# Gated cross attention and a quantised feed-forward: the normalised tokens transposed before their scale is known

**Profiler page.** One profiled execution on the slowest core, in us unless ns is written; L12 is line 12 of the kernel. 1 busy time (PEld: TensorE's weight loads), 2 busy tenths in 40 slices (PEclk: granted clock), 3 DMA queues, 4 the chain that ended last, 5 costly groups with the idle time before them and its releaser, 6 DMA issues. The chain is left out here.

```text
span 593.4 us, 10965 instructions
## 1 busy us (share of the span) xinstructions
PE 521.7 (88%) x3921; PEld 455.7 (77%) x3921; DVE 409.6 (69%) x1077; ACT 297.6 (50%) x858; POOL 123.6 (21%) x137
## 2 busy tenths in 40 slices
PE   2999999999999999999999999998729999700798
PEld 2988889888988988988898898886618888500798
DVE  4779744754764584575567458658667988999894
ACT  3635532632543362254344335426424559987990
POOL 3001301220221121022013103212131019920000
PEclk9999999999999999999999999999958999955699
DMA  7922001101100110110011001005001000100042
GB/s 267 363 81 72 2 0 54 38 1 49 38 3 0 53 35 0 53 35 0 18 35 35 0 2 36 2 1 160 1 18 29 9 0 1 33 2 1 1 124 89
DMA packets 18478, 25.86 MB, mean 44 GB/s; under 512 B 1216, under 2 KB 15808, under 8 KB 18448
## 3 DMA queue, kind: packets, MB, share of 16 engines
q1 hardware_dynamic: 18192, 25.17, 12.8%
q0 software_dynamic: 256, 0.30, 0.2%
HBM read 21.27 MB, written 4.19 MB: 43 GB/s over the span
## 5 line engine op out<-in xcount | busy, mean ns | idle before, releaser
L805 ACT ACTIVATE probs<-bank,nmax 128x129 f32<-128x129 f32 x256 | 90.9, 368 | 117.9 <-DVE nmax L1133 117.7
L1552 POOL TENSOR_TENSOR probs<-probs,rinv 128x512 f32<-128x512 f32 x64 | 66.7, 1043 | 337.3 <-DVE rinv L1141 337.3
L608 PE MATMUL bank<-wv,ctxT 128*128 128x512 f32 x384 | 94.2, 397 | 0.0
L600 PE MATMUL bank<-ctxT,wk 128*128 128x256 f32 x672 | 88.9, 282 | 0.0
L600 PEld LDWEIGHTS bank<-ctxT,wk 128*128 128x128 f32 x672 | 83.6, 188 | 0.0
L608 PEld LDWEIGHTS bank<-wv,ctxT 128*128 128x128 f32 x384 | 70.5, 188 | 16.9 <-issue 1.2
L1145 DVE COPY pT<-bank 128x512 f32<-128x512 f32 x64 | 43.7, 683 | 20.7 <-PE bank L671 18.7
L786 ACT ACTIVATE oT<-bank 128x256 fp32r<-128x256 f32 x64 | 24.7, 386 | 59.9 <-PE bank L680 59.9
L600 PE MATMUL bank<-xnT,wq 128*128 128x256 f32 x336 | 54.7, 298 | 0.0
L805 ACT ACTIVATION_READ_ACCUMULATOR probs<-bank,nmax 128x1 f32 x256 | 52.0, 203 | 0.0
L600 PEld LDWEIGHTS bank<-xnT,wq 128*128 128x128 f32 x336 | 43.2, 188 | 7.2 <-issue 1.2
(11 more groups left out here) (170 smaller groups left out, 809.9 us busy)
## 6 DMA issues: line engine op xcount, KB each, us to landing
craw<-in_ctx SPq DMA_DIRECT2D x8, 512.0 KB, 3.3
stage<-in_L_xattn_Wkv SPq DMA_DIRECT2D x8, 512.0 KB, 11.5
xa<-in_x SPq DMA_DIRECT2D x8, 256.0 KB, 2.7
xr<-in_x SPq DMA_DIRECT2D x8, 256.0 KB, 2.8
x_scratch<-y SPq DMA_DIRECT2D x7, 256.0 KB, 2.1
x2all<-x_scratch SPq DMA_DIRECT2D x1, 1792.0 KB, 8.2
xres<-x_scratch SPq DMA_DIRECT2D x6, 256.0 KB, 2.9
out<-yout SPq DMA_DIRECT2D x6, 256.0 KB, 2.2
```

The costliest lines, as they stand in the source:

```text
L600: last = mm(bk[:, n * TG:(n + 1) * TG], wt[a][:, k, f], act_t[b][:, k, :], start=(k == 0 and i == 0), stop=(k == kk - 1 and i == len(TERMS ...
L608: last = mm(bk[:, :], ctxT[a][:, k, b * S:(b + 1) * S], wv[w][:, k, h * 512:(h + 1) * 512], start=(k == 0 and i == 0), stop=(k == KC - 1 a ...
L805: last = nc.scalar.activation(probs[:, c % 2, u, 0:NK], score_bank[c % 2][h][:, b * QW:b * QW + NK], ACT.Exp, bias=nmax[:, c % 2, u:u + 1] ...
L1552: G.tensor_tensor(probs[:, c % 2, :, 0:S], probs[:, c % 2, :, 0:S], rinv[:, c % 2, :].rearrange("p (u o) -> p u o", o=1).to_broadcast([P, ...
```

**Starting point.**

| | before |
|---|---|
| time, median of 3 | 596.36 us |
| the profiled execution: time, span | 595.47 us, 593.4 us |
| mean granted clock of TensorE | 0.951 of full |
| busy: PE, DVE, ACT, POOL | 521.7, 409.6, 297.6, 123.6 us |
| attention's last matmul ends | about 430.9 us |
| first gate matmul starts | 444.22 us |
| last copy of a gate unit starts | 482.57 us |
| matmuls of the up projection end | about 515 us |
| matmuls of the down projection start | about 553 us |

**Task.**

```python
def act_qdq(x):                              # one scale for the whole tensor
    qmax = 2.0 ** (ACT_BITS - 1) - 1.0       # ACT_BITS = 16
    scale = jnp.maximum(jnp.max(jnp.abs(x)) / qmax, 1e-12)
    return jnp.clip(jnp.round(x / scale), -qmax - 1.0, qmax) * scale
...
def _L0_ffn_ref(x, w_gate, w_up, w_down):
    x = act_qdq(x)
    up = act_qdq(x @ lpbq_dequant(w_up).T)
    gate = act_qdq(x @ lpbq_dequant(w_gate).T)
    sig = fixed_qdq_u16(jax.nn.sigmoid(gate))
    gate = act_qdq(gate * sig)
    o = act_qdq(gate * up)
    return o @ lpbq_dequant(w_down).T
...
x = x + jnp.tanh(g_xattn[0]) * _L0_xattn_ref(_layernorm(x), ctx_2048, ...)   # x is (16, 128, 256)
x = x + jnp.tanh(g_ffn[0]) * _L0_ffn_ref(_layernorm(x), ...)                 # w_gate, w_up: (768, 256)
```

**Modification.** Each pair of `x2all` is now normalised by ACT, without the scale (factor and offset of its row: those of the first 14 batches are worked out while attention's last matmuls run), and transposed by PE into a PSUM bank of its own. Pairs 0 to 6 are transposed before the scale is known, pair 7, which holds the last group, after the sixth gate unit. The scale is multiplied in when a bank is read into the 16-bit `xi`: by DVE for pairs 0 and 1, by ACT for the others. For pairs 2 to 7 ACT then writes a float copy and `xT[0]`, and POOL the remainder `xT[1]`; for pairs 0 and 1 DVE keeps the remainder. DVE takes the largest and the smallest values of two gate units with one instruction each, once both units are copied. The diff, cut:

```diff
-        xi = sb("xi", [P, 2, 2, D], I16)
         early = ExitStack()
         stack[0] = early
-        xf = sb("xf", [P, 2, 2, D])
+        xi = sb("xi", [P, 4, KD, TG], I16)
+        xnlast = sb("xnlast", [P, 2, D])
...
+        x_bank = [bank[i] for i in (2, 3, 4, 5, 1, 6, 7, 1)]
...
+                last_pair = t == NT // 2 - 1
+                pe.wait_ge(xn2_ready, t + 1)
+                if t == 5:
+                    pe.wait_ge(x2_ready, NG)
+                if last_pair:
+                    pe.wait_ge(xi_scalar, 3)
                 for k in range(KD):
                     for b in range(2):
-                        last = nc.tensor.transpose(unit_bank[t % 2][:, (2 * k + b) * P:(2 * k + b + 1) * P],
-                                                   xf[:, t % 2, b, k * P:(k + 1) * P], ident[:, :])
+                        src = xnlast[:, b, k * P:(k + 1) * P] if last_pair else x2all[:, 2 * t + b, k * P:(k + 1) * P]
+                        last = nc.tensor.transpose(x_bank[t][:, (2 * k + b) * P:(2 * k + b + 1) * P], src, ident[:, :])
                 last.then_inc(xt_done, 1)
 
+            for t in range(NT // 2 - 1):
+                x_transposes(t)
             global_max(0)
-            for t in range(2):
-                x_transposes(t)
             for m in range(2):
                 for tg in range(4):
                     for j in range(KI):
                         n = (m * 4 + tg) * KI + j
                         if m == 0 and j == 0:
-                            pe.wait_ge(xt_lo, 2 * tg + 2)
+                            if tg:
+                                pe.wait_ge(xt_lo_pool, 2 * tg)
+                            else:
+                                pe.wait_ge(xt_lo, 2)
+                        if n in (2, 3):
+                            pe.wait_ge(xi_scalar, n - 1)
...
-                        if m == 0 and tg == 0 and j in (1, 3):
-                            x_transposes(2 + j // 2)
                         if m == 1 and tg == 0 and j == 1:
                             global_max(1)
-                    if m == 0 and tg < 2:
-                        x_transposes(2 * tg + 4)
-                        x_transposes(2 * tg + 5)
+                    if m == 0 and tg == 0:
+                        x_transposes(NT // 2 - 1)
...
+            def x_normalise(t):
+                last_pair = t == NT // 2 - 1
+                if t == 0:
+                    act.wait_ge(x2all_in, 16)
+                if t == 0 or last_pair:
+                    act.wait_ge(xaffine, 2 if last_pair else 1)
+                for b in range(2):
+                    n = 2 * t + b
+                    last = nc.scalar.activation(xnlast[:, b, :] if last_pair else x2all[:, n, :], x2all[:, n, :],
+                                                ACT.Identity, bias=fa[:, 3, n:n + 1], scale=rs3[:, 0, n:n + 1])
+                last.then_inc(xn2_ready, 1)
+
+            root(0)
+            x_normalise(0)
+            root(1)
+            for t in range(1, 6):
+                x_normalise(t)
+            root(2)
+            x_normalise(6)
+            root(3)
+
+            def x_integers(t):
+                act.wait_ge(xt_done, t + 1)
+                if t in (4, 5):
+                    act.wait_ge(xt_lo, t - 3)
+                elif t > 5:
+                    act.wait_ge(xt_lo_pool, t - 5)
+                high(xi[:, t % 4, :, :], x_bank[t][:, :].rearrange("p (k s) -> p k s", k=KD),
+                     small[:, 5:6]).then_inc(xi_scalar, 1)
 
             def x_high(t):
-                act.wait_ge(xt_done, t + 1)
-                high(xT[0][:, :, t * TG:(t + 1) * TG],
-                     unit_bank[t % 2][:, :].rearrange("p (k s) -> p k s", k=KD)).then_inc(xt_hi, 1)
+                if t < 2:
+                    act.wait_ge(xi_vector, t + 1)
+                else:
+                    act.wait_ge(xi_scalar, t - 1)
+                    high(xfloat(t), xi[:, t % 4, :, :])
+                high(xT[0][:, :, t * TG:(t + 1) * TG], xi[:, t % 4, :, :]).then_inc(xt_hi, 1)
...
-            x_float(0)
-            for t in range(1, 3):
-                x_float(t)
-                x_high(t - 1)
-            x_float(3)
-            for tg in range(4):
-                for j in range(KI):
-                    gu(0, tg * KI + j)
-                    if tg == 0 and j in (1, 3):
-                        x_high(2 + j // 2)
-                    if tg < 2 and j in (2, 4):
-                        x_float(2 * tg + 3 + j // 2)
-                if tg < 2:
-                    x_high(2 * tg + 4)
-                    x_high(2 * tg + 5)
+            x_high(0)
+            x_high(1)
+            x_integers(2)
+            x_integers(3)
+            x_high(2)
+            x_high(3)
+            for n in range(4 * KI):
+                gu(0, n)
+                if n in (1, 2, 4, 8):
+                    t = {1: 4, 2: 5, 4: 6, 8: 7}[n]
+                    x_integers(t)
+                    x_high(t)
+                if n == 3:
+                    x_normalise(NT // 2 - 1)
...
+                    if u == "F8":
+                        dve.wait_ge(x2_stats, 2 * (NG - 1) - 1)
+                        root_start(mean_var[:, 0:known, 1], root_columns(slice(0, known)), EPS_LN)
                     if u in ("V01", "V10", "F8") and not first:
                         x2_range(g - 1, y[:, :, :])
+                    if u == "F8":
+                        root_end(0, root_columns(slice(0, known)))
+                        x_offsets(slice(0, known))
...
             link(V.reciprocal(s1(5), s1(4)))
-            link(V.tensor_scalar(fa[:, 2, :], rs3[:, 0, :], s1(5), None, ALU.mult))
-            link(V.scalar_tensor_tensor(out=fa[:, 3, :], in0=mean_var[:, :, 0], scalar=-1.0, in1=fa[:, 2, :],
-                                        op0=ALU.mult, op1=ALU.mult))
-            V.memset(pause[:, :], 0.0).then_inc(xaffine, 1)
-            dve.wait_ge(x2all_in, 16)
-            for b in range(2):
-                last = V.tensor_scalar(xi[:, 0, b, :], x2all[:, b, :], fa[:, 2, b:b + 1], fa[:, 3, b:b + 1],
-                                       ALU.mult, ALU.add)
-            last.then_inc(xi_first, 1)
+            for t in range(2):
+                dve.wait_ge(xt_done, t + 1)
+                V.tensor_scalar(xi[:, t, :, :], x_bank[t][:, :].rearrange("p (k s) -> p k s", k=KD), s1(5), None,
+                                ALU.mult).then_inc(xi_vector, 1)
+            x_offsets(slice(known, NT))
 
             def x_low(t):
                 dve.wait_ge(xt_hi, t + 1)
-                low(xT[1][:, :, t * TG:(t + 1) * TG], unit_bank[t % 2][:, :].rearrange("p (k s) -> p k s", k=KD),
+                low(xT[1][:, :, t * TG:(t + 1) * TG], xi[:, t % 4, :, :],
                     xT[0][:, :, t * TG:(t + 1) * TG]).then_inc(xt_lo, 1)
 
-            def gu_maximum(m, n):
+            def gate_range(n):
+
                 tg, j = n // KI, n % KI
-                q = m * 4 * KI + n
-                dve.wait_ge(gu_out, q + 1)
-                src = (gate, up)[m][:, j, tg * 512:(tg + 1) * 512]
-                if m == 0:
-                    V.tensor_reduce(amax[:, 0, n:n + 1], src, AX.X, ALU.max)
-                    return V.tensor_reduce(amax[:, 0, 4 * KI + n:4 * KI + n + 1], src, AX.X, ALU.min, negate=True)
-                return V.tensor_reduce(amax[:, 1, n:n + 1], src, AX.X, ALU.max, apply_absolute_value=True)
+                dve.wait_ge(gu_out, n + 2)
+                src = gate[:, j:j + 2, tg * 512:(tg + 1) * 512]
+                V.tensor_reduce(amax[:, 0, n:n + 2], src, AX.X, ALU.max)
+                return V.tensor_reduce(amax[:, 0, 4 * KI + n:4 * KI + n + 2], src, AX.X, ALU.min, negate=True)
...
-            for n in range(4 * KI):
-                last = gu_maximum(0, n)
-                if n in (1, 3):
-                    x_low(2 + n // 2)
-                if n in (KI - 1, 2 * KI - 1):
-                    x_low(4 + 2 * (n // KI))
-                    x_low(5 + 2 * (n // KI))
+            for n in range(0, 4 * KI, 2):
+                last = gate_range(n)
...
-            pool.wait_ge(xaffine, 1)
-            pool.wait_ge(x2all_in, 16)
-            for t in range(1, NT // 2):
-                if t >= 2:
-                    pool.wait_ge(xf_ready, t - 1)
-                for b in range(2):
-                    n = 2 * t + b
-                    last = G.tensor_scalar(xi[:, t % 2, b, :], x2all[:, n, :], fa[:, 2, n:n + 1], fa[:, 3, n:n + 1],
-                                           ALU.mult, ALU.add)
-                last.then_inc(xi_ready, 1)
+            for t in range(2, NT // 2):
+                pool.wait_ge(xt_hi, t + 1)
+                hi = xT[0][:, :, t * TG:(t + 1) * TG]
+                G.tensor_tensor(xT[1][:, :, t * TG:(t + 1) * TG], xfloat(t), hi.bitcast(F32),
+                                ALU.subtract).then_inc(xt_lo_pool, 1)
```

(95 more changed lines are left out.)

**Outcome.** The kernel needs nearly the same time, 0.3% less.

The changed kernel takes 593.42 us (median of 13 runs, 592.32 to 595.93), the kernel before 596.06 us beside it (13 runs, 593.24 to 597.02). The ratio is 0.997, with a 95% interval of 0.9956 to 0.9983: 1.0 to 2.6 us less. (The ratio is not the quotient of the two medians, which is 0.9956.)

What follows compares the result with a forecast made beforehand. Bounds: a serial DVE and ACT chain until the first gate matmul, then PE working without a gap through the gate units. 2.6 + 2.6 - 1.1 - 0.5 = 3.6 us gained, giving 592.8 us, range 589.4 to 595.4.

Steps and rivals of the forecast that it cites:

- the sum: Whole kernel: gains of 2.6 and 2.6 us less costs of 1.1 and 0.5 us, 3.6 us saved.
- The short chain: From the scale's reciprocal to the first gate matmul: 3.1 us instead of 5.66, a gain of 2.6 us.
- PE's freed time: Gate units on PE: transposes of five of six pairs leave from between the units, a gain of 2.6 us.
- The seventh pair's wait: Gate units: the seventh pair's transposes may wait some 0.5 us for ACT, counted as a loss.
- The slow clock: First gate units: clock 0.51 over 5.8 us stays, as early transposes end near 435 us; otherwise some 2.9 us more gained.
- I expect it to delay no root by more than 0.3 us: Before the scale is known: normalising on ACT, while it was idle, delays no root by more than 0.3 us.
- The pair of extremes: End of the gate units: reducing the last two together puts about 1.1 us behind the last copy, a loss.
- ACT as a bottleneck: Gate units: PE stands still for ACT's pairs 4 to 7, losing 7.6 us, about 599.9 us; slower by over 0.3%: 0.07.

**Why the prediction was nearly right.**

593.42 us lies in the range given, 589.4 to 595.4, and faster was the forecast; the 592.8 us named were 0.6 us too low. Of the 3.6 us that the sum promised, the trace shows about 2.0 to 2.1, and the times 1.0 to 2.6 by the interval. That the named time came so close is partly luck, since by the trace the sum was 1.6 us too large. "At full clock" below means that half of the time with the slow clock behind the first gate matmul is taken off.

**The main cause** is that work was moved ahead of the moment at which the scale becomes known; by the trace that saved 3.92 us at full clock, of which two costs took 1.95 back. From the reciprocal of the scale to the first gate matmul the kernel before needed 5.66 us and the changed one 3.12: rounding, conversion and remainder remain, while the passes that applied the rows' factors, made floats and transposed them are gone from behind it. And five of the six pairs that were transposed between gate units no longer are. With those five put back between units, and the rest of the change left alone, the kernel took 594.29 us, a ratio of 0.9986 to before instead of 0.997. Their intervals overlap, so it is the trace that decides: still 3.12 us from the reciprocal to the first gate matmul, and the gate units, from there to their last copy, back at their length of before (35.48 us against 35.50, at full clock; 34.12 in the changed kernel). No run took the short chain away by itself; its gain is read from the traces, and all five of the changed kernel and its variants have the 3.12 us.

**The short chain: right.** It was priced at 3.1 us from rows for DVE instructions of 128x512 at 0.69 us, and took 3.12; the gain was put at 2.6 us and is 2.54.

**PE's freed time: right in kind, too large.** Five pairs were counted as 2.6 us, by a row that gives eight transposes (two pairs) 1.04 us. But the next gate matmul starts 0.79 us after the first of those eight, so the row's duration overlaps what follows:

```profile
465.15 1.04 PE L728 MATMUL bank<-ident,xf 128*128 128x128 f32 x8
...
465.94 16.59 PE L746 MATMUL bank<-xT,wg 128*128 128x512 f32 x72
```

By starts five pairs are about 2.0 us. The seventh pair's wait, put at 0.5 us, was 0.65 us for ACT's normalising, in a break of 1.06 us between gate matmuls (456.04 to 457.10 us). The net gain at full clock is 1.38 us where 2.1 was counted.

**The slow clock: stayed, as forecast.** It was slow for 5.48 us behind the first gate matmul, against 5.70 before. The transposes that were expected to end near 435 us ended at about 438.3. In two variants of the changed kernel the slow time was 2.92 and 3.96 us, so it is not the same in every execution.

**The step that failed: "I expect it to delay no root by more than 0.3 us".** The root meant is that of a variance, which ACT takes for DVE; the normalising that the change gave to ACT stood in front of it. ACT was idle on average, but it works in order, and the ten normalising instructions of pairs 1 to 5 took 5.01 us. A root of one column, on which the last group's output, its statistics and so the scale depend, had its input from an instruction of DVE at 435.10 us and started at 436.42, against 0.19 us from one to the other before; DVE sat idle for 1.06 us. From the first statistics of the last group to the reciprocal of the scale the loss is 0.89 us, 11.41 against 10.52, since the root over all 16 columns, now one over two, gave 0.13 us back. Taking that root after three pairs instead of five brought the stretch from 11.41 to 10.39 us, and the kernel to 592.02 us beside 594.88 before, a ratio of 0.9949. The Trainium skill says in "TensorE: Matmul & The Clock Gate", section "Architectural detail: the array is 16× 32×32, not 1× 128×128", that ACT's queue is strict first in, first out. This trace agrees, with the 1.06 us.

**The pair of extremes: right.** Two instructions of 1.22 and 1.21 us stand behind the last gate copy instead of two of 0.69 and 0.68; 1.1 us were expected and 1.06 measured. With the extremes taken unit by unit the 1.06 us came back, the gate units kept their length at full clock within 0.14 us, and the kernel took 591.47 us beside 594.88 before; part of that, 1.28 us by the trace, is a clock that rose earlier. What the pair saves, some 0.16 us of DVE's time for two units (2.26 us from start to start of the two against 2.42), is spent where DVE waits for copies anyway. The Trainium skill gives in "VectorE: DVE Perf Modes", section "The TRN2 errata — SBUF-src ops pay a fixed extra latency per instruction", (N + 151)/0.96 ns for an fp32 tensor_tensor add of N elements. Carried over to these reductions, for which that section gives no figure, it is an estimate of 1224 ns for 1024 elements. The trace agrees, with 1.22 us.

**ACT as a bottleneck: did not happen.** The way to the other side, PE standing still for ACT's rounding of pairs 4 to 7, cost only that one break of 1.06 us, which holds the wait of 0.65 us. ACT fell behind there: it had been busy almost without a pause from 450.56 us on. The slow clock at the start is not what saved PE: where it lasted 2.9 us instead of 5.5, the wait was 0.71 us.

Signed, from the trace at full clock: -2.54 for the chain, -1.38 for PE, +0.89 for the root, +1.06 for the extremes, together -1.97 us. With the last two undone together, the second root after three pairs and the extremes unit by unit, the same sum is -4.35 us, and the kernel took 590.59 us against 594.88, 4.29 us less.

**What to carry to other kernels.**

A linear step may run ahead of a global maximum that only scales it: apply the factor when the result is read. Before filling an engine's idle time, look for short instructions in its queue on which another engine depends, and split the filler so that they fall between its pieces. Batching two instructions into one saved DVE 0.16 us for two units here, where DVE was not the limit, and cost 1.06 us at the end; at the end of a chain on which a scale hangs, keep the last pieces small.

**What the runs showed that was not expected.**

Between the first gate matmul and the rise of the clock to full lay 2.9 us (extremes one by one), 4.0 (second root earlier), 5.5 (the change), 5.7 (before, and both edits) and, with transposes among the units, 5.9. Half of that, 1.5 to 3.0 us, is time lost, as much as the whole effect under study. What picks the moment stays open. Keeping PE at work ahead did not settle it: in the changed kernel transposes went on to about 438.3 us, the clock fell at 440.3, and the gate units, from 445.04, still started slow; with the second root earlier the clock fell at 435.9 us while transposes were still running.

The first copy of the key weights started anywhere from 13.59 to 15.17 us in six profiles whose code is the same there, and the shift stayed: in the five without the dip below, the last group's statistics follow 414.40 to 414.45 us behind that copy. One profile in six shows a dip of the clock in attention's tail, which cost 0.92 us. So two single profiles can rank two kernels wrongly, as they do here by their spans, 593.4 and 593.8 us; measured from a common event, they give 2.0 to 2.1 us less, inside the interval of the times.
